# Four graph layers in one kernel: three, four and three rows-by-matmul per body, their comparisons in one operation out of PSUM, and ScalarE's one-hots in layer 3

### Which function is being tuned?

```python
def gat(x, src, dst, w, w_edge):                 # layers 0, 1, 3: softmax over the edges of a target
    xp = x @ w
    alpha = leaky_relu(score_src(xp)[src] + score_dst(xp)[dst] + edge_score)
    ex = exp(alpha - segment_max(alpha, dst)[dst])
    return segment_sum(xp[src] * (ex / segment_sum(ex, dst)[dst]), dst)

def layer2(x, src, dst):                         # layer 2: plain normalised sum, eight products
    return sum(relu(segment_sum((x @ W[k])[src] * norm, dst) + b[k]) * coeff[:, k] for k in range(8))

for layer in layers:
    x = x + layer(relu(layernorm(x)))            # 3,125 x 128, float32
```

### What does the change do?

Layers 0, 2 and 3 pick 3, 4 and 3 steps of a body in place of 2, 3 and 2, two hands to each pick. The source numbers come as one row; TensorE spreads it over the partitions into PSUM (`spread_row`), and VectorE compares it with all 25 blocks in one operation, one pick ahead of TensorE's bursts. In layer 3 the target one-hots are made by ScalarE (`hot3`) as Relu(1 - |target - column|). `keep_pick` runs two hands after the pick's first burst. The bank of the source row is shared with small results, which moved. Waits and loads of the source rows are adapted.

```diff
-PICKS = {0: 2, 1: 0, 2: 3, 3: 2}
+PICKS = {0: 3, 1: 0, 2: 4, 3: 3}
...
-            PICK_HANDS = HANDS // PN // 2 * 2 if PN else 0
+            PICK_HANDS = HANDS // PN if PN else 0
+            PICK_BURSTS = min(PICK_HANDS, 3)
...
-                pick_src = [scan_tmp[:, q * PN * P:(q + 1) * PN * P] for q in range(2)]
+                pick_src = [a_edge[:].rearrange("p c h -> p (c h)")[0:1, q * PN * P:(q + 1) * PN * P] for q in range(2)]
                 pick_home = {0: hs[:].rearrange("p b f -> p (b f)"), 2: A3[:, 3328:3328 + NP], 3: A3[:, 0:NP]}[L]
                 pick_hots = [pick_home[:, j * NP // 2:(j + 1) * NP // 2].bitcast(BF16).rearrange("p (b e) -> p b e", e=P) for j in range(2)]
                 pick_banks = (4, 5) if L == 2 else (4, 4)
+                spread_src = ps[:, 7 if L == 0 else 6, 0:P]
...
-                        sp.dma_start(pick_src[q], rows.rearrange("s e -> (s e)").unsqueeze(0).broadcast_to([P, PN * P])).then_inc(src_in[q], 16)
+                        sp.dma_start(pick_src[q], rows.rearrange("s e -> (s e)").unsqueeze(0)).then_inc(src_in[q], 16)
...
-                            sp.wait_ge(pick_hot, (i + 1) * PN)
-                            load_src(i + 4, q)
+                            sp.wait_ge(pick_row, (i + 1) * PN)
+                            load_src(min(i + 4, BODIES - 1) if isinstance(i, int) else i + 4, q)
...
+                    def hot3(i, h):
+
+                        if h == 0:
+                            steps = dst_step[:, i * BODY:(i + 1) * BODY] if isinstance(i, int) else dst_step[:, bass.ds(i * BODY, BODY)]
+                            act.copy(topped[:, :, 0], steps).then_inc(dst_near, 1)
+                            act.wait_ge(dst_near, i + 1)
+                            act.sem_inc(act_turns, 1)
+                        slot = (h % SLOTS) * HAND
+                        for j in range(HAND):
+                            s = h * HAND + j
+                            last = act.activation(onehot[:, slot + j, :], iota_row[:], ACT.Abs, scale=-1.0, bias=topped[:, s, 0:1])
+                        last.then_inc(hot_far, 1)
+                        act.wait_ge(hot_far, i * HANDS + h + 1)
+                        act.sem_inc(act_turns, 1)
+                        four = onehot[:, slot:slot + HAND, :]
+                        act.activation(four, four, ACT.Relu, scale=-1.0, bias=ones[:, 0:1]).then_inc(hot_ready, 1)
...
                                 act_last.then_inc(extras_ready, 1)
+                                hot3(i, h)
...
+                    def pick_hots_of(i, q, k):
+
+                        dve.wait_ge(pick_row, i * PN + (k + 1))
+                        if k or not isinstance(i, int):
+                            dve.wait_ge(picked, i * PN + (k + 1))
+                        row = spread_src.unsqueeze(1).broadcast_to([P, NB, P])
+                        dve.tensor_tensor(pick_hots[(q * PN + k) % 2], row, node_no[:].unsqueeze(2).broadcast_to([P, NB, P]), ALU.is_equal).then_inc(pick_hot, 1)
...
-                    def pick_hots_of(i, q, k):
-
-                        if k == 0:
-                            dve.wait_ge(src_in[q], (i + 2 - q) * 8)
-                        dve.wait_ge(picked, i * PN + (k - 1 + 2))
-                        for b in range(NB):
-                            last = dve.tensor_scalar(pick_hots[(q * PN + k) % 2][:, b, :], pick_src[q][:, k * P:(k + 1) * P], node_no[:, b:b + 1], None, ALU.is_equal)
-                        last.then_inc(pick_hot, 1)
...
-                                pick_hots_of(i, q, h // PICK_HANDS)
+                                if h // PICK_HANDS + 1 < PN:
+                                    pick_hots_of(i, q, h // PICK_HANDS + 1)
+                                else:
+                                    pick_hots_of(i + 1, 1 - q, 0)
...
-                            hot(i, ahead)
+                            if L != 3:
+                                hot(i, ahead)
...
-                            if PN and not isinstance(i, int) and h >= 3 and (h - 3) % PICK_HANDS == 0 and (h - 3) // PICK_HANDS < PN:
-                                keep_pick(i, q, (h - 3) // PICK_HANDS)
+                            if PN and not isinstance(i, int):
+                                for k in range(PN):
+                                    if h == min(k * PICK_HANDS + PICK_BURSTS, HANDS - 1):
+                                        keep_pick(i, q, k)
...
+                    def spread_row(i, q, k):
+
+                        if k == 0:
+                            pe.wait_ge(src_in[q], (i + 2 - q) * 8)
+                        if k or not isinstance(i, int):
+                            pe.wait_ge(pick_hot, i * PN + k)
+                        pe.matmul(spread_src, ones[0:1, :], pick_src[q][0:1, k * P:(k + 1) * P], start=True, stop=True).then_inc(pick_row, 1)
+
+                    def spread_next(i, q, h):
+
+                        k = h // PICK_HANDS
+                        if L == 3 and h >= 4:
+                            pe.wait_ge(dst_read, i + 2)
+                        if k + 1 < PN:
+                            spread_row(i, q, k + 1)
+                        else:
+                            spread_row(i + 1, 1 - q, 0)
+
                     def pick(i, q, h):
 
-                        k, piece = divmod(h - 1, PICK_HANDS)
-                        if k >= PN or piece >= 2:
+                        k, burst = divmod(h, PICK_HANDS)
+                        if k >= PN or burst >= PICK_BURSTS:
                             return
-                        if piece == 0:
+                        if burst == 0:
                             if k == 0:
                                 pe.wait_ge(part_cut, cuts)
-                            pe.wait_ge(pick_hot, i * PN + (k + 1))
                             pe.wait_ge(pick_kept, i * PN + (k + 1 + 2 * PN - len(set(pick_banks))))
-                        for b in range(13 * piece, min(13 * piece + 13, NB)):
+                        n = -(-NB // PICK_BURSTS)
+                        for b in range(burst * n, min(burst * n + n, NB)):
                             mm = pe.matmul(ps[:, pick_banks[(q * PN + k) % 2], 0:3 * width], pick_hots[(q * PN + k) % 2][:, b, :],
                                            triple[:, b, :, :].rearrange("p j w -> p (j w)"), start=(b == 0), stop=(b == NB - 1))
-                        if piece:
+                        if burst == PICK_BURSTS - 1:
                             mm.then_inc(picked, 1)
...
+                            picks = PN and not isinstance(i, int)
+                            if picks and h % PICK_HANDS == 0 and h // PICK_HANDS < PN:
+                                spread_next(i, q, h)
...
-                            if PN and h and not isinstance(i, int):
+                            if picks:
                                 pick(i, q, h)
```

More of the change, by code:

```diff
@@ L282, in row_pass @@
             hot_ready = sem(f"L{L}_hot_ready")
+            hot_far, dst_near = sem(f"L{L}_hot_far"), sem(f"L{L}_dst_near")
             multiplied = sem(f"L{L}_multiplied")
@@ L314, in row_pass @@
                 pick_hot, picked, pick_kept = sem(f"L{L}_pick_hot"), sem(f"L{L}_picked"), sem(f"L{L}_pick_kept")
+                pick_row = sem(f"L{L}_pick_row")
                 rest = hs[:] if L == 2 else tab3 if L == 3 else tab[:, :, 0:width]
@@ L327, in landed @@
                 return (i - q) * (8 * (HAND - made)) + 16 * HAND
+            spread_tops = ps[:, 6, 256:288] if L == 0 else ps[:, 7, 0:32]
             def turned_scores(k):
@@ L389, in load_src, with end_src @@
                         rows = src_rows[first:first + PN, :] if isinstance(first, int) else src_rows[bass.ds(first, PN), :]
-                        sp.dma_start(pick_src[q], rows.rearrange("s e -> (s e)").unsqueeze(0).broadcast_to([P, PN * P])).then_inc(src_in[q], 16)
+                        sp.dma_start(pick_src[q], rows.rearrange("s e -> (s e)").unsqueeze(0)).then_inc(src_in[q], 16)
+                    def end_src():
+                        for q in range(2):
+                            sp.wait_ge(src_in[q], 16 * (BODIES // 2 - q))
                     if PN:
@@ L398, in _ @@
                                 for q in range(2):
-                                    sp.wait_ge(pick_hot, (u * 2 + q + 1) * PN)
+                                    sp.wait_ge(pick_row, (u * 2 + q + 1) * PN)
                                     load_src(u * 2 + q + 4, q)
-                            for q in range(2):
-                                sp.wait_ge(src_in[q], 16 * (BODIES // 2 - 1))
+                            sp.wait_ge(pick_row, (BODIES - 3) * PN)
+                            load_src(BODIES - 1, 0)
+                            end_src()
                         return
@@ L454, in _ @@
                     for q in range(2):
-                        serve(BODIES - 4 + q, q, False)
+                        serve(BODIES - 4 + q, q, q == 0)
                     if L == 0:
@@ L703, in shift @@
```

(25 more changed lines are left out.)

### What does the profiler show before the change?

The page is one execution under the profiler, slowest core; times in us unless marked ns, Lnnn a source line. Parts: engine busy times, 40 slices in busy tenths (PEclk is TensorE's granted clock), DMA queues, the critical chain, the costliest instruction groups (busy, mean ns, idle before and its releaser), DMA issues. The chain is left out here.

```text
span 4770.2 us, 79607 instructions
## 1 busy us (share of the span) xinstructions
PE 2848.2 (60%) x14428; PEld 1928.9 (40%) x14429; DVE 3164.5 (66%) x13336; ACT 1476.6 (31%) x4390; POOL 3107.0 (65%) x3189
## 2 busy tenths in 40 slices
PE   6355555555367777777726666666573556555555
PEld 6234443434233333344424444444432344444444
DVE  3466666666466666666767777777555677677777
ACT  1244454545256666666720000000041111111112
POOL 4577777773477777777227777777607766666662
PEclk7577777777588888888958887888685777677676
DMA  6334434444333333333212222222303323323322
GB/s 141 89 109 108 110 108 108 109 108 90 67 81 82 79 75 80 81 81 90 19 35 58 57 59 57 57 57 57 45 21 90 78 72 77 78 68 77 77 68 44
DMA packets 176699, 363.63 MB, mean 76 GB/s; under 512 B 59703, under 2 KB 96575, under 8 KB 175947
## 3 DMA queue, kind: packets, MB, share of 16 engines
q0 software_dynamic: 102016, 214.32, 21.2%
q1 hardware_dynamic: 74314, 146.06, 9.7%
HBM read 321.03 MB, written 39.92 MB: 76 GB/s over the span
## 5 line engine op out<-in xcount | busy, mean ns | idle before, releaser
L377 POOL DMA_INDIRECT gath<-table,idx_ring x1452 | 1421.3, 979 | 577.5 <-issue 412.8
L377 POOL DMA_INDIRECT A<-table,idx_ring x1452 | 1405.1, 968 | 483.4 <-issue 401.8
L951 PE MATMUL ps<-weighted,onehot 128*128 128x133 f32 (+2 forms) x4160 | 918.9, 375 | 698.0 <-DVE A L819 391.9
L819 DVE TENSOR_TENSOR A<-A,ps 128x133 f32 (+3 forms) x1664 | 594.8, 357 | 914.7 <-PE ps L951 391.2
L951 PEld LDWEIGHTS ps<-weighted,onehot 128*128 128x128 f32 x4160 | 696.3, 230 | 849.3 <-issue 716.3
L634 DVE TENSOR_SCALAR onehot<-iota_row,dst_step 128x128 f32<-128x128 f32 x2932 | 655.7, 294 | 7.7 <-DVE last_max L724 3.7
L928 PE MATMUL ps<-A 128*128 128x384 bf16 (+1 forms) x3000 | 652.7, 377 | 0.0
L603 DVE TENSOR_SCALAR A<-scan_tmp,node_no 128x128 bf16<-128x128 f32 x3000 | 608.8, 296 | 58.9 <-issue 58.9
L557 ACT COPY weighted<-weights 128x20 f32<-128x20 f32 (+2 forms) x520 | 109.2, 210 | 1118.5 <-PE ps L951 1107.2
L253 POOL DMA_INDIRECT gath<-table,idx_step x128 | 135.5, 1058 | 471.0 <-DMA table<-hs 168.8
L928 PEld LDWEIGHTS ps<-A 128*128 128x128 bf16 x3000 | 336.8, 112 | 254.5 <-issue 117.4
(11 more groups left out here) (394 smaller groups left out, 3471.7 us busy)
## 6 DMA issues: line engine op xcount, KB each, us to landing
A<-hot_rows SPq DMA_DIRECT2D x52, 512.0 KB
dst_hi<-hot_rows SPq DMA_DIRECT2D x52, 512.0 KB
gath<-table,idx_ring POOLq DMA_INDIRECT x1452
A<-table,idx_ring POOLq DMA_INDIRECT x1452
A<-dst_rows SPq DMA_DIRECT2D x26, 512.0 KB, 5.6
dst_hi<-dst_rows SPq DMA_DIRECT2D x26, 512.0 KB
hot_rows<-A SPq DMA_DIRECT2D x26, 512.0 KB, 3.1
hot_rows<-dst_hi SPq DMA_DIRECT2D x26, 512.0 KB
```

The lines of the kernel that those rows point to most:

```text
L377: pool.indirect_dma_start(ring[q][:, s, 0:width], None, table, bass.IndirectOffsetOnAxis(ap=idx_ring[:, q, s:s + 1], axis=0)).then_inc(row ...
L819: dve.tensor_tensor(a, a, ps[:, (h % DEPTH) * GPH + g, 0:W], ALU.add).then_inc(flushed, 1)
L951: mm = pe.matmul(ps[:, (h % DEPTH) * GPH + j // GROUP, 0:W], hots[s], rhs, start=(j % GROUP == 0), stop=(j % GROUP == GROUP - 1))
```

### How long did it take before?

| what | value |
|---|---|
| time, median of three runs | 4766.43 us (4766.25 to 4771.4) |
| the profiled execution: time, span | 4772.03 us, 4770.2 us |
| busy: TensorE, VectorE | 2848.2 us (60%), 3164.5 us (66%) |
| busy: ScalarE, GpSimd | 1476.6 us (31%), 3107.0 us (65%) |
| TensorE's granted clock, mean | 0.762 of full speed |

### What happened to the run time?

The kernel now needs 4.4% more time.

The changed kernel took 4980.42 us (median of four runs, 4976.05 to 4982.75) against 4768.64 us of the kernel before: ratio 1.0443, 95% interval 1.0425 to 1.0461, 212 us slower. The profiled execution took 4982.07 us.

The account below looks back on a forecast made before the run. It took the `keep_pick` chain to bound layers 0 and 3, and a 9 us chain per two hands layer 2. Sum: 50 - 22 - 16 = 12 us more, about 4780 us, range 4670 to 4870.

Parts of the forecast that it names:

- this wait: Layers 0 and 3, from the second pick on: TensorE's first burst waits for `keep_pick`, which VectorE runs behind the next comparison.
- the comparison: VectorE: 25 comparisons become one operation over 3,200 columns, put at 3.5 us by the slope of reductions out of PSUM.
- The whole chain of two hands: Layer 0: broadcast, comparison, one-hots, flushes, `keep_pick`, two bursts and a hand in a row, 13.3 us, twice a body.
- slower the likelier case: Whole kernel: slower was given 0.50, faster 0.41 and same 0.09.
- the length of the first burst: TensorE, first burst of pick matmuls after `keep_pick` in layer 0's chain: put at 3.0 us.
- +50 us from layer 0: Layer 0: a body takes 41.3 us, 2.2 us more than before; 50 us lost.
- -22 us from layer 3: Layer 3: same chain with `weigh` for the one-hots and a longer body start on ScalarE; 43.5 us a body, 22 us won.
- -16 us from layer 2: Layer 2: two alternating banks, chain of 9 us per two hands, 36.1 us a body; 16 us won.
- the four hands outside the two chains: Layer 0: the other four hands of a body were put at 14.7 us, making 41.3 us a body.
- the broadcast, put at 0.4 us: Layer 0's chain, first link: broadcast of the source row ahead of the comparison, 0.4 us.
- the hand, put at 0.8 us: Layer 0's chain: the hand between the first and second burst, 0.8 us.
- the stated counter-case: More overlap, GpSimd's pace binds in all three layers: 290 us less, 4480 us; half gives 4620. Faster had chance 0.41.

### Why was the prediction wrong: the right wait, in a body sized too short?

**The main cause.** In layers 0 and 3 all picks use one PSUM bank, so TensorE may begin a pick only when VectorE's `keep_pick` has read the one before out of it. The change put three picks two hands apart and `keep_pick` behind the next comparison of 3.49 us. TensorE then stood 129.3 us of 600 in layer 0 and 123.4 us of 600 in layer 3 before its pick matmuls, with no such wait before the change. Moving `keep_pick` ahead of that comparison, same work, brought the time from 4980.42 to 4549.65 us; giving layer 2, which alternates two banks, a single bank raised it to 5280.74 us. So the order of one read costs 431 us here. With it moved, the change is a gain of 217 us on the kernel before (4766.26 us in those runs), by far the most of it in layer 3: from its first refill of the index ring to its last that layer took 936 us in place of 1100. TensorE's mean granted clock did not fall with the change: in layers 0 and 3 it was 0.76 and 0.71 before and 0.78 and 0.72 after.

**What was right.** The prediction named this wait, the layers that have it and the one that hasn't, and its links: broadcast of the source row, comparison, one-hots, flushes, `keep_pick`, first burst, hand, second burst. Most links had the right size: the comparison was put at 3.5 us and took 3.49. The whole chain of two hands was put at 13.3 us, twice a body, and took 13.2 to 15.8 us in layer 0 and 14.1 to 15.4 us in layer 3. It called slower the likelier case, at even odds.

**What failed: the sum of the rest of the body, and the length of the first burst.** 4780 us was forecast, of it +50 us from layer 0, -22 us from layer 3 and -16 us from layer 2. Measured were +161, +72 and -38 us. That the sum pointed the right way, by 12 us of 212, was in part luck: one of its three terms had the wrong sign.

- Layer 0 was put at 41.3 us a body and took 45.9 us. The larger part of the miss is the four hands outside the two chains. They were put at 14.7 us without a row for any part, and took 15.1 and 20.5 us in turn, 3.1 us more in the mean. VectorE began comparisons late there, because it had not come that far in its own queue: 4.2 us after the broadcast in one body and 7.1 to 7.4 us in the next, where the loop turns and VectorE shows no instruction for 2.8 to 3.0 us. And its steps for the next body's weights waited for TensorE's transposes, which stand behind the slow bursts: 56.1 and 58.1 us in 600.
- The smaller part is the two chains, 14.1 us each in the mean, 1.6 us more for both. The first burst was sized at 3.0 us, from the mean of all pick matmuls before the change. Behind the wait its 13 matmuls took 4.0 to 4.3 us; the 12 of the second burst, right behind it, took 2.15 us. A mean over both levels of the clock does not tell what a burst costs that follows an idle stretch. The Trainium skill, "TensorE: Matmul & The Clock Gate", Part 1 on the HAM clock gate, says that an idle array is put back to half its clock. The trace agrees for these bursts: behind a wait of 6.25 us the granted clock was 0.57, in the next burst 1.00. In the kernel that has `keep_pick` moved, 25 of 44 first bursts in layer 0 took 2.3 us and the others 2.8 to 4.0 us. No row stood behind two other links either: the broadcast, put at 0.4 us, took 0.5, and the hand, put at 0.8 us, took 1.1 to 1.2.
- Layer 3 was put at 43.5 us, a gain, and took 47.4 us, a loss. The same happens there: first bursts of 4.1 to 4.6 us behind the wait, and VectorE waited 58.9 us in 600 for the turned maximum that stands behind one of them.
- Layer 2 gained more than forecast (35.0 us a body, not 36.1): most of its comparisons follow one another at 8.0 to 8.2 us, where the chain was put at 9 us per two hands, and most of its bursts of 13 took 2.28 us; its granted clock went from 0.82 to 0.96.

**What the stated counter-case got right.** The prediction also gave a faster case, 4480 us: if the chain overlapped more, GpSimd's pace of one gather in 1.26 us would bind again, with 36.5 us a body in layers 0 and 3 and 35.3 in layer 2. With `keep_pick` moved layer 3 reached 36.8 us and layer 2 35.0 us a body, GpSimd's pace; layer 0 stayed at 38.3 us, 44.9 us of 600 still lost to ScalarE's rows. In the kernel before, GpSimd waited 86.1 us of 600 in layer 3 for VectorE's `weighted` (44.4 us a body). The shorter comparisons and ScalarE's one-hots together remove that: with two picks as before and all else changed this wait was 3.9 us, and the kernel took 4555.93 us.

What share of the 431 us is the half clock of the bursts and what is the wait itself was not separated: with `keep_pick` moved the granted clock rose too, from 0.78 to 0.87 in layer 0 and from 0.72 to 0.86 in layer 3. An estimate from the lengths of the bursts: the two behind a wait took 8.4 us together in layer 0 and 8.9 in layer 3, and would take 4.7 and 4.8 at the lengths without it. That is about 4 us of the 7.6 and 10.6 us by which the move shortened a body. With two picks a body the wait was gone as well (7.4 us of 600 in layer 0) while the clock stayed at 0.78 and 0.77, but that kernel does less work and so does not separate the two.

### What carries over to other kernels?

When a producer alternates with a reader on one buffer, look where the reader's read stands in its own queue: an operation put ahead of it can be added to every turn, however cheap it is in total. Read what frees the buffer first, then start the next long operation, or give the producer a second buffer. When a chain is added up, give the stretches outside it rows of their own as well: here they held the larger part of the miss. And where a trace shows two lengths for the same burst, as here, size one that will follow a wait by the longer, not by the mean.

### What was not expected of the hardware?

TensorE's granted clock did not follow its busy time, which is itself longer at the lower clock. Busy time by stage of the kernel before (PE, PEld, DVE, ACT, POOL, then granted clock, DMA share, GB/s), layers 0, 2 and 3:

```profile
400.00:1000.00 600.00, 339.65 (x1907) 245.41 (x1904) 395.82 (x1841) 296.45 (x737) 441.39 (x459) 0.76 0.41 109
2600.00:3200.00 600.00, 391.58 (x2263) 277.65 (x2262) 441.31 (x2030) 3.48 (x16) 455.56 (x475) 0.82 0.23 58
3800.00:4400.00 600.00, 347.25 (x2030) 249.94 (x2028) 427.35 (x1931) 76.87 (x164) 397.61 (x405) 0.71 0.30 75
```

The same of the changed kernel:

```profile
400.00:1000.00 600.00, 393.96 (x2015) 246.32 (x2015) 347.76 (x977) 255.09 (x629) 357.79 (x379) 0.78 0.32 89
2800.00:3400.00 600.00, 475.45 (x2929) 318.70 (x2928) 450.43 (x953) 3.70 (x17) 454.03 (x480) 0.96 0.20 53
4000.00:4600.00 600.00, 421.00 (x2260) 273.83 (x2261) 331.24 (x814) 264.40 (x670) 348.13 (x367) 0.72 0.25 66
```

The same of the kernel with `keep_pick` moved:

```profile
400.00:1000.00 600.00, 446.22 (x2423) 294.94 (x2420) 415.23 (x1180) 299.59 (x749) 431.36 (x454) 0.87 0.37 107
2600.00:3200.00 600.00, 476.78 (x2939) 319.94 (x2940) 452.73 (x962) 3.70 (x17) 454.07 (x480) 0.96 0.19 53
3600.00:4200.00 600.00, 470.74 (x2886) 321.31 (x2884) 420.73 (x1041) 334.42 (x851) 456.20 (x473) 0.86 0.30 83
```

Without the waits layers 0 and 3 went from 0.78 and 0.72 to 0.87 and 0.86. Layer 3 of that kernel is as busy on TensorE as layer 2 (470.74 and 476.78 us) and has a lower clock (0.86 against 0.96). Its idle time is hardly longer in total (129 and 123 us of 600) and lies in shorter pieces: at most 2.2 us in layer 3, while layer 2 has nine above 3 us. What the rows show of layer 3 is where the clock was low: the first burst of a body took 3.1 to 4.1 us for 13 matmuls, at a granted clock of 0.55 in one of them, and the bursts after it 2.4 us, at 1.00. Ahead of that first burst stand some 10 us of small matmuls and row sums with gaps of up to 1.6 us. What decides between the two levels was not found out. Such a first burst and the one after it, in the same view:

```profile
3806.42:3809.50 3.08, 3.08 (x11) 1.44 (x10) 3.05 (x6) 2.84 (x8) 2.45 (x3) 0.55 0.36 101
3814.57:3816.90 2.33, 2.33 (x15) 1.17 (x12) 2.33 (x1) 1.93 (x6) 1.81 (x2) 1.00 0.24 60
```

The turn of VectorE's loop, every second body, in the timeline of the changed kernel:

```profile
753.29 0.29 DVE L851 TENSOR_TENSOR A<-A,ps 128x133 f32 x1 [0.63 <-DVE A L851]
756.33 3.49 DVE L624 TENSOR_TENSOR hs<-ps,node_no 128x3200 bf16<-128x3200 f32 x1 [2.75 <-issue]
```

Between the last flush of a turn and the first operation of the next lie 2.75 us in which VectorE waits for nothing that the profile shows, 17.1 us of 600 in the group of the comparisons. The kernel before had such gaps before its comparisons too (26.8 us in 8 of them in the same window), so they did not come with the change, but they belong in a sum of VectorE's queue. What fills them was not looked into.
